# Folding a row norm into a weight matrix, interleaving VectorE chains, a third mask buffer, and moved planning blocks in a graph-attention and mixture-of-experts kernel

**Profile.** The page is one execution under the profiler, slowest core; times in us unless marked ns, Lnnn a source line. Parts: engine busy times, 40 slices in busy tenths (PEclk is TensorE's granted clock), DMA queues, the critical chain, the costliest instruction groups (busy, mean ns, idle before and its releaser), DMA issues.

```text
span 519.9 us, 8563 instructions
## 1 busy us (share of the span) xinstructions
PE 374.6 (72%) x1852; PEld 284.4 (55%) x1852; DVE 289.7 (56%) x1219; ACT 302.3 (58%) x697; POOL 296.6 (57%) x331
## 2 busy tenths in 40 slices
PE   1537756556567999999999928999999999980000
PEld 0436746555455675676666615666668888870000
DVE  4375777676757587676578672333222323234891
ACT  3569857575637769678666412445435566663450
POOL 5021157575747127777777777777777543333551
PEclk9976666685766999999999977999999999995555
DMA  7735341615276444465466173659966789915992
GB/s 208 226 111 173 122 132 53 204 55 165 86 252 177 139 130 134 120 204 162 136 212 185 60 234 103 197 186 323 276 198 187 200 229 269 255 44 194 343 359 84
DMA packets 84514, 92.63 MB, mean 178 GB/s; under 512 B 8792, under 2 KB 64256, under 8 KB 84464
## 3 DMA queue, kind: packets, MB, share of 16 engines
q1 hardware_dynamic: 76048, 74.69, 47.6%
q0 software_dynamic: 8416, 17.38, 9.8%
HBM read 62.30 MB, written 29.75 MB: 177 GB/s over the span
## 4 chain that ended last, share of the span: by engine, by line
PE 51%; DVE 16%; ACT 11%; issue 7%; DMA 6%; POOL 4%; DVEq 1%; ACTq 1%; SPq 1%; POOLq 0%
PE bank L1139 20%; PE bank L1124 5%; PE bank L1128 4%; DMA y_buf<-y_dram 4%; PE bank L1131 4%; PE bank L1130 4%; ACT xn L510 3%; POOL rows_dram L460 3%; PE bank L1107 3%; ACT att L554 3%; PE bank L1150 2%; PE bank L1040 2%; DVE x_all L990 2%; PE bank L1050 2%; DVE yT L934 1%
## 5 line engine op out<-in xcount | busy, mean ns | idle before, releaser
L423 POOL DMA_INDIRECT y_dram<-y_sb,dest x135 | 130.7, 968 | 80.0 <-DVE y_sb L942 33.9
L460 POOL DMA_INDIRECT rows_dram<-pay,row_i x128 | 125.2, 978 | 62.8 <-issue 36.7
L1139 PE MATMUL bank<-act_h,w_now 128*128 128x512 f32 (+2 forms) x424 | 149.1, 452 | 15.9 <-DVE yT L934 15.8
L590 ACT ACTIVATE act_h<-bank,b_cols 128x512 f32<-128x512 f32 (+2 forms) x212 | 111.0, 532 | 72.1 <-PE bank L1131 41.5
L1139 PEld LDWEIGHTS bank<-act_h,w_now 128*128 128x128 f32 x424 | 71.0, 192 | 38.3 <-DVE yT L934 20.0
L942 DVE COPY y_sb<-bank 128x512 f32<-128x512 f32 (+2 forms) x53 | 26.4, 497 | 57.6 <-PE bank L1150 57.6
L1128 PE MATMUL bank<-xT_hi,w_now 128*128 128x512 f32 x100 | 51.4, 514 | 7.9 <-issue 6.9
L934 DVE TENSOR_SCALAR yT<-bank,b_cols 128x512 f32<-128x512 f32 (+2 forms) x53 | 29.5, 556 | 45.0 <-PE bank L1139 43.9
L1124 PE MATMUL bank<-xT,w_small 128*128 128x128 f32 (+1 forms) x224 | 48.0, 312 | 0.8 <-ACT act_h L590 0.8
L1027 PE MATMUL bank<-ident,xn 128*128 128x128 f32 x64 | 14.6, 368 | 39.0 <-ACT xn L510 38.2
L1130 PE MATMUL bank<-xT_lo,w_now 128*128 128x512 f32 x100 | 41.2, 412 | 0.2 <-DVE xT_lo L915 0.2
(11 more groups left out here) (150 smaller groups left out, 715.7 us busy)
## 6 DMA issues: line engine op xcount, KB each, us to landing
w_now<-in_L_ffn_W_dram SPq DMA_DIRECT2D x53, 256.0 KB, 4.5
w_now<-w_dram SPq DMA_DIRECT2D x25, 512.0 KB, 4.1
y_buf<-y_dram SPq DMA_DIRECT2D x16, 512.0 KB, 5.3
w_small<-in_L_ffn_W_dram SPq DMA_DIRECT2D x28, 256.0 KB, 3.8
xg<-rows_dram SPq DMA_DIRECT2D x25, 260.0 KB
x_all<-in_x_dram SPq DMA_DIRECT2D x16, 256.0 KB, 4.2
adj_ring<-in_adj_dram SPq DMA_DIRECT2D x16, 256.0 KB, 3.5
w_dram<-y_sb SPq DMA_DIRECT2D x8, 512.0 KB, 3.9
```

Of the source, the lines that this page charges most:

```text
L423: pool.indirect_dma_start(y_dram, bass.IndirectOffsetOnAxis(ap=dest[:, q % DESTS, t:t + 1], axis=0), y_sb[:, q % YS, t, :], None).then_inc ...
L460: pool.indirect_dma_start(rows_dram, bass.IndirectOffsetOnAxis(ap=row_i[:, k, j * G + g:j * G + g + 1], axis=0), pay[:, j % SLOTS, g, :], ...
L590: act.activation(act_h[:, i % 2, c, 0:rows_of(i)], bank[5 + c % 2][:, 0:rows_of(i)], ACT.Gelu, bias=column(b1_cols, which_expert, c)).then ...
L1139: pe.matmul(bank[7][:, 0:rows_of(q)], w2_now[:, q % W2S, c * P:(c + 1) * P], act_h[:, q % 2, c, 0:rows_of(q)], start=c == 0, stop=c == C - ...
```

**Starting point.**

| what | value |
|---|---|
| median of 3 runs | 521.45 us (520.65 to 522.63) |
| profiled execution: time, span | 521.62 us, 519.9 us |
| PE / DVE / ACT / POOL busy, share of the span | 72% / 56% / 58% / 57% |
| ACT busy in 40 to 60 us | 18.25 of 20 us |
| PE busy in 40 to 60, 180 to 200, 300 to 320, 320 to 340 us | 14.36, 19.05, 8.33, 20.00 us |
| granted TensorE clock in the same stretches | 0.67, 1.00, 0.66, 1.00 |
| POOL busy in 200 to 220 us, in 280 to 300 us | 15.36, 15.49 us |
| row scatters (L460) | 128, mean 978 ns, about 1.27 us from start to start |

**Computes.**

```python
# x (64, 128, 128), adj (64, 128, 128) of 0 and 1, W (128, 128), a (256, 1)
def reference(...):
    x = x + gnn(layernorm(x), adj, W, a)
    x = x + ffn(layernorm(x), Wg, bg, W1, b1, W2, b2)

def gnn(input, adj, W, a):
    h = input @ W
    s = einsum('bnf,f->bn', h, a[:128, 0] + a[128:, 0])
    e = leaky_relu(s, 0.2)[:, :, None]
    att = softmax(where(adj > 0, e, -9e15), axis=2)
    return elu(einsum('bij,bjf->bif', att, h))

def ffn(x, Wg, bg, W1, b1, W2, b2):          # 8 experts, hidden size 512
    gate_logits = xf @ Wg + bg
    top_w, top_i = top_k(gate_logits, 2)
    top_w = softmax(top_w)
    # each token: sum over its 2 experts of top_w * (gelu(x @ W1[e] + b1[e]) @ W2[e] + b2[e])
```

**Change tried.**

- The first norm is not applied to x any more. x itself is turned and multiplied by a weight matrix whose columns had their means taken off (one more small matmul at the start, with identity minus 1/128), and ScalarE multiplies by each row's 1/std where it copies h out of PSUM: four operations with a scale in place of two without.
- `choose` becomes a generator. In the zone its operations are issued one at a time between those of the mask, the ELU and the second norm's statistics; what is left runs at the end of the step.
- The mask has three buffers in place of two.
- The last three `plan` calls stand one each in the first three turns of the third loop, in place of ahead of it.

```diff
-        mask = sb("mask", [P, 2, G, N])
+        MASKS = 3
+        mask = sb("mask", [P, MASKS, G, N])
...
+            pool.tensor_scalar(centre[:], ident[:], -1.0 / D, None, ALU.add).then_inc(centre_made, 1)
...
-            def normalise(j):
-                if 0 <= j < NB:
-                    act.wait_ge(back_made, j + 1)
-                    wait(act, xT_done, j - 1)
-                    for g in range(G):
-                        last = act.activation(xn[:, j % 2, g, :], x_all[:, j * G + g, :], ACT.Identity,
-                                              bias=back[:, j % 2, 0, g:g + 1], scale=rstd[:, j % 2, 0, g:g + 1])
-                    last.then_inc(normed, 1)
...
@@ copy_h
-                    act.activation(flat(h_sb[:, j % 2, 0:3]), bank[5 if j + 1 < ZONE else 0][:, 0:3 * (D + 1)], ACT.Copy)
-                    act.activation(h_sb[:, j % 2, 3], bank[7 if j + 1 < ZONE else 2][:, 0:D + 1], ACT.Copy).then_inc(h_copied, 1)
+                    act.wait_ge(back_made, j + 1)
+                    home, other = (5, 7) if j + 1 < ZONE else (0, 2)
+                    for g in range(G):
+                        source = bank[other][:, 0:D + 1] if g == 3 else bank[home][:, g * (D + 1):(g + 1) * (D + 1)]
+                        last = act.activation(h_sb[:, j % 2, g], source, ACT.Copy, scale=rstd[:, j % 2, 0, g:g + 1])
+                    last.then_inc(h_copied, 1)
...
@@ choose
-                link(dve.tensor_reduce(first[:, k, 0:m], source, AX.X, ALU.max))
+                yield from linked(dve.tensor_reduce(first[:, k, 0:m], source, AX.X, ALU.max))
...
+            def linked(instruction):
+                done[0] += 1
+                mark = done[0]
+                instruction.then_inc(route, 1)
+                yield
+                dve.wait_ge(route, mark)
...
+            def further(chain):
+                next(chain, None)
...
@@ make_mask
-                    wait(dve, att_done, j0 - 1)
+                    wait(dve, att_done, j0 - MASKS + 1)
...
@@ back_part
                     dve.tensor_reduce(edges...)
+                    further(chain)
...
                     for g in range(G):
+                        further(chain)
                         last = dve.bn_stats(stats2[:, g, :], x_all[:, j3 * G + g, :])
...
                     for g in range(G):
+                        further(chain)
                         last = dve.bn_aggr(mv[:, t % 2, 1, g, :], stats2[:, g, :])
...
@@ zone loop of VectorE
+                n = group_ending(t - 5)
+                chain = choice(n)
                 front(t)
                 copy_logits(t - 5)
                 elu_low(t - 3)
+                further(chain)
+                further(chain)
                 make_mask(t)
+                further(chain)
                 elu_high(t - 3)
-                back_part(t)
-                n = group_ending(t - 5)
+                back_part(t, chain)
+                for _ in chain:
+                    pass
                 if n is not None:
-                    dve.wait_ge(logit_copied, t - 4)
-                    choose(n, 0)
-                    choose(n, 1)
                     place(n)
...
-            plan_after(len(GROUPS) - 1)
-            plan(len(PHASES) - 2)
-            plan(len(PHASES) - 1)
             for i in range(AFTER, NQ + 2):
                 add_bias(i - 2)
                 if i + 1 < NQ:
                     turned_low(i + 1)
                     find_dest(i + 1)
                 copy_y(i - 2)
+                if i - AFTER < 3:
+                    plan(len(PHASES) - 3 + i - AFTER)
...
@@ turn_x of TensorE
-                    pe.wait_ge(normed, j + 1)
+                    pe.wait_ge(x_in[j % XS], j // XS * 16 + 16)
```

More of the change, by code:

```diff
@@ L100, in gat_moe @@
         x_all = sb("x_all", [P, B, D])
-        mask = sb("mask", [P, 2, G, N])
-        xn = sb("xn", [P, 2, G, D])
+        MASKS = 3
+        mask = sb("mask", [P, MASKS, G, N])
+        centre = sb("centre", [P, P])
+        w_centred = sb("w_centred", [P, D + 1])
         RING = 3
         adj_ring = sb("adj_ring", [P, RING, G, N])
-        xnT = sb("xnT", [P, G, N])
+        xT_here = sb("xT_here", [P, G, N])
         h_sb = sb("h_sb", [P, 2, G, D + 1])
@@ L208, in gat_moe @@
         pad_step, spare_out, pad_made, pads_out = sem("pad_step"), sem("spare_out"), sem("pad_made"), sem("pads_out")
-        a_summed, wT_done, wT_copied, ws_done, ws_copied = (
-            sem("a_summed"), sem("wT_done"), sem("wT_copied"), sem("ws_done"), sem("ws_copied"))
+        a_summed, wT_done, wT_copied, ws_done, ws_copied, wc_done, wc_copied, centre_made = (
+            sem("a_summed"), sem("wT_done"), sem("wT_copied"), sem("ws_done"), sem("ws_copied"),
+            sem("wc_done"), sem("wc_copied"), sem("centre_made"))
         w_high, w_low = sem("w_high"), sem("w_low")
@@ L213, in gat_moe @@
         log_made, guess_made, newton_step, back_made = sem("log_made"), sem("guess_made"), sem("newton_step"), sem("back_made")
-        normed, normed2 = sem("normed"), sem("normed2")
+        normed2 = sem("normed2")
         xT_done, xT_copied = sem("xT_done"), sem("xT_copied")
@@ L393, in _ @@
                                pattern=[[-1, P]], channel_multiplier=1).then_inc(ident_made, 1)
+            pool.wait_ge(ident_made, 1)
+            pool.tensor_scalar(centre[:], ident[:], -1.0 / D, None, ALU.add).then_inc(centre_made, 1)
             pool.memset(eps[:], EPS)
@@ L477, in _ @@
             act.activation(w_gat_s[:, D:D + 1], bank[1][:, 0:1], ACT.Copy).then_inc(ws_copied, 1)
+            act.wait_ge(wc_done, 1)
+            act.activation(w_centred[:], bank[1][:, 128:128 + D + 1], ACT.Copy).then_inc(wc_copied, 1)
             act.wait_ge(tables_made, 1)
@@ L517, in copy_xT @@
                     wait(act, h_done, j)
-                    act.activation(flat(xnT), bank[0][:], ACT.Copy).then_inc(xT_copied, 1)
+                    act.activation(flat(xT_here), bank[0][:], ACT.Copy).then_inc(xT_copied, 1)
             def normalise2(j):
@@ L553, in scale_mask @@
                     for g in range(G):
-                        last = act.activation(att[:, g, :], mask[:, j % 2, g, :], ACT.Identity, bias=att_b[:, g:g + 1],
+                        last = act.activation(att[:, g, :], mask[:, j % MASKS, g, :], ACT.Identity, bias=att_b[:, g:g + 1],
                                               scale=att_a[:, g:g + 1])
@@ L559, in _ @@
                 exps(t)
-                normalise(t - 1)
                 scale_mask(t - 2)
@@ L656, in choose @@
                 source = logits[:, graphs] if k == 0 else work[:, 1, 0:m]
-                link(dve.tensor_reduce(first[:, k, 0:m], source, AX.X, ALU.max))
[L658 to L661, removed]
+                yield from linked(dve.tensor_reduce(first[:, k, 0:m], source, AX.X, ALU.max))
+                yield from linked(dve.tensor_tensor(work[:, 0, 0:m], source, over_experts(first[:, k, 0:m]), ALU.is_ge))
+                yield from linked(dve.tensor_tensor(work[:, 0, 0:m], work[:, 0, 0:m], rev_all, ALU.mult))
+                yield from linked(dve.tensor_reduce(key[:, k, 0:m], work[:, 0, 0:m], AX.X, ALU.max))
+                yield from linked(dve.tensor_tensor(chosen[:, k, 0:m], over_experts(key[:, k, 0:m]), rev_all, ALU.is_equal))
                 if k == 0:
-                    link(dve.scalar_tensor_tensor(work[:, 1, 0:m], chosen[:, 0, 0:m], LOW, logits[:, graphs],
+                    yield from linked(dve.scalar_tensor_tensor(work[:, 1, 0:m], chosen[:, 0, 0:m], LOW, logits[:, graphs],
                                                   ALU.mult, ALU.add))
@@ L667, in choose @@
                     before = (GROUPS[n - 1][1] - GROUPS[n - 1][0]) * G
-                    link(dve.tensor_copy(member[:, :, 0:1], upto[:, :, before:before + 1]))
-                link(dve.tensor_tensor(member[:, :, 1:m + 1], chosen[:, 0, 0:m].rearrange("p b e -> p e b"),
+                    yield from linked(dve.tensor_copy(member[:, :, 0:1], upto[:, :, before:before + 1]))
+                yield from linked(dve.tensor_tensor(member[:, :, 1:m + 1], chosen[:, 0, 0:m].rearrange("p b e -> p e b"),
                                        chosen[:, 1, 0:m].rearrange("p b e -> p e b"), ALU.add))
@@ L676, in choose, with choice @@
                 last.then_inc(scanned, 1)
+            def choice(n):
+                if n is not None:
+                    dve.wait_ge(logit_copied, GROUPS[n][1])
+                    yield from choose(n, 0)
+                    yield from choose(n, 1)
+            def further(chain):
+                next(chain, None)
             def place(n):
@@ L799, in scale_mask @@
                     for g in range(G):
-                        last = dve.tensor_scalar(att[:, g, :], mask[:, j2 % 2, g, :], att_a[:, g:g + 1], att_b[:, g:g + 1],
+                        last = dve.tensor_scalar(att[:, g, :], mask[:, j2 % MASKS, g, :], att_a[:, g:g + 1], att_b[:, g:g + 1],
                                                  ALU.mult, ALU.add)
```

(20 more changed lines are left out.)

**After the run.** Change in run time: -4.1%.

| | before | after |
|---|---|---|
| median | 522.04 us | 501.41 us (497.71 to 502.0) |
| ratio, 95% interval | | 0.9594 (0.9542 to 0.9645) |
| profiled execution: time, span | 521.62, 519.9 us | 501.51, 499.8 us |
| mean granted TensorE clock | 0.846 | 0.867 |

A forecast was written before the change was run, and what follows sets the result against it. Prediction took the ScalarE-VectorE loop to bound zone steps, GpSimd's row scatters the first quad, and nearly full TensorE and GpSimd the second loop. Gains of 11 + 1 + 4 = 16 us gave 505.5 us, range 498 to 514.

The forecast's parts named there:

- An ordinary step of the zone wins 0.3 us, with a copy of h of 1.6 us: Zone: mask scaling starts about 1 us earlier, h copy grows from 0.76 to 1.6 us; net 0.3 us a step, 3 in all.
- Nothing at the start: Start of the zone, first batch: the forecast sum of 11 + 1 + 4 us named no separate gain here.
- Each step with a choice wins 3.5 to 4 us: Zone, t = 6, 8, 10: third mask removes a 2.1 us wait, 12 of 14 hidden choice links give about 2 us.
- GpSimd's 48 scatters bound the gain ahead of the first quad at 12 us; 11 taken: Before first quad: 48 scatters at 1.27 us, 61 us, starting near 62 us, let rows land at most 12 us earlier.
- 1 us in the second loop: Second loop: TensorE 95% busy and GpSimd nearly full, so only 1 us is won.
- The plans: 9 us lost before, 6 left, 4 won: Near 301 us: three 3.8 us plans cost TensorE about 9 us; spread, each outlasts its pause by about 2 us.
- The strongest way to slower: Zone: choice links and longer h copy delay 13 steps by 0.85 us each, nothing won elsewhere, 532 us; chance of slower 0.06.

**Why the prediction was right, and where its terms were off.**

Faster was forecast, 505.5 us in a range of 498 to 514; the median is 501.4 us. Forecast were 16 us, measured 20.6. The mechanisms named were the right ones in the main; one term is missing, and the largest was held down by a bound that did not hold.

**The main cause is the folded norm.** With the fold alone the kernel before took 508.6 us, 13.1 less; with the norm put back into the changed kernel it took 510.8 us, 9.4 more. The three plans spread over three quads alone brought 5.1 us (516.6 us); put back into one block they cost the changed kernel 5.6 us (507.0 us). Interleaved choice and third mask bring the least on top of these: 501.4 us with them, and 521.7 − 13.1 − 5.1 = 503.5 us would be had without them if the other two add up. Taken away one at a time they cost 1.2 us (the choice serial) and 1.7 us (two masks) by the medians, 4.0 and 2.7 by the ratios to the kernel before timed beside them, whose intervals overlap with the changed kernel's. They are not worth nothing by themselves: ahead of the first quad choice and masks without the fold won 7.3 us, the fold without them 10.8.

- **An ordinary step of the zone wins 0.3 us, with a copy of h of 1.6 us.** Too small. From t = 2 to t = 6 a step of the first loop went from 9.32 to 8.74 us, 0.6 us less. The 1.65 us of the norm had delayed the scaling of the mask, which now starts when its factors are made. The copy of h in four pieces takes 1.12 us, not 1.6: a piece takes 0.37 us and the next starts about 0.25 us behind it, where the norm's four, from which the price was taken, took 0.48 us each, 0.39 us apart.
- **Nothing at the start.** This is a step that failed. The first batch had waited for its statistics, its norm and then its turning, one behind the other. Now x is turned (from 8.9 us) while the factors from its statistics are still being made (10.7 to 11.1 us), and the attention factors of the first batch are ready at 16.2 us in place of 19.7. Those 3.5 us were in no term of the sum. The kernel with the norm put back has them at 19.8 us again.
- **Each step with a choice wins 3.5 to 4 us.** Near in size: t = 6, 8 and 10 went from 14.5, 17.8 and 16.4 us to 10.9, 14.4 and 13.4, so 3.6, 3.3 and 3.0 less. Wrong in part as to why: mask wait and hidden links had the whole of it. The fold alone takes 2.3 us from each of the last two of these steps; with the norm put back they are as short as with it (14.4 and 13.3 us). The mask wait alone is worth little once the rest is there, though it falls from 23.6 us in the zone to none. And the prediction did not name what stands longest in the last two steps: one small operation of VectorE, held up while GpSimd subtracts, in the chain of waits of the kernel before:

```profile
89.32 3.37 DVE member L669
...
115.97 2.03 DVE member L669
```

It takes 0.27 us elsewhere. GpSimd's next scatter waited for the work behind it. By the lengths, an estimate, 3.09 + 1.75 = 4.8 us of GpSimd's two pauses of 3.6 and 3.4 us come from this. In every kernel with the fold, or with choice and masks, VectorE is further on when GpSimd comes to these subtractions, little or nothing is left to do behind them, and the pause is 0.2 to 0.9 us. No run takes the hold-up away alone.
- **GpSimd's 48 scatters bound the gain ahead of the first quad at 12 us; 11 taken.** The mechanism was right: in the kernel after, the chain of waits runs on GpSimd from 60 to 125 us. The bound was not, and this is the step that cost the sum most. Nor does it follow from its own numbers: a choice begun near 62 us and 61 us of scatters leave 20 us ahead of the 143.2 us at which the rows had landed, not 12. The 48th scatter starts 16.0 us earlier: 9.3 because the first pair is placed at 59.6 us in place of 68.9, and 6.7 because the scatters with what comes between them take 64.8 us, where they took 71.5. The first quad begins 15.2 us earlier. GpSimd's own pace, which no part of the change touches, is why the parts don't add: 10.8 us by the fold alone, 7.3 by choice and masks alone, 14.1 to 15.2 together.
- **1 us in the second loop.** From the first matmul of quad 0 to that of quad 16 (a quad is 512 rows of expert work) it took 151.8 us before, 149.15 after. The other kernels took 148.5 to 151.5, so about 1 of the 2.7 us is within what executions differ by. What won the rest wasn't isolated.
- **The plans: 9 us lost before, 6 left, 4 won.** The won part is near: 5.1 us alone, 2.7 in the two traces before and after. The loss before was mis-sized: from quad 16 to quad 20 it took 42.4 us, 14 more than four quads at 7.1 us, since TensorE waited 11.7 us through all three plans and then ran its first matmuls at a granted clock of 0.60. The 2 us by which a spread plan outlasts the pause are right for the first two, 9.1 to 9.2 us a turn; but in some executions the clock falls behind that wait too, and the turn takes 11 us. The third plan costs more, a turn of 10.4 us at full clock: yT comes 1.3 us behind the plan's last operation, where the program also loads expert numbers into registers, and TensorE waits 3.1 us. So 7.6 us are left with no fall of the clock (choice serial) and 11.3 in the changed kernel's trace, not 6.

Sum: 15.2 + 2.7 + 2.7 us by the two traces, against 11 + 1 + 4 forecast. The under-count is the start of the zone and the ordinary steps, which the bound of 12 us had no room for. The median lies 4.1 us below the forecast; that it is inside the range is owed to the range's 7.5 us on that side. The 4 us for the plans came out near partly by luck, since the loss before and the loss left were both put too low.

The strongest way to slower, a longer copy of h and the choice's links that delay every step while nothing else is won, did not come: the copy grew by 0.4 us and the removal of the norm gave more than that.

**What to carry to other kernels.**

A scaling by row can be moved behind the matmul, into the copy out of PSUM that is made anyway; look then not only at the operation saved but at what no longer waits for the statistics, above all in the first step, where nothing else overlaps. Where several parts of a change feed one serial engine, price them by when that engine starts and by its pauses: the first adds up, the second can be won only once. A block of small VectorE operations is hidden only if it is shorter than the pause it is put into; otherwise it costs the rest of its length at every place, and perhaps TensorE's clock. And before a long step is priced by its number of links, look for one link in it that takes more than ten times its usual time: here it was 3.36 us in place of 0.27.

**What the runs showed of the hardware that was not expected.**

**A short wait may or may not cost TensorE's clock.** In the kernel after, TensorE had been at 1.00 (2.4 GHz) and was idle for 1.91 us before 293.7 us; in the next 4.4 us the granted clock was 0.66, between its two levels. With the choice run as one serial chain and all else of the change kept, the same place followed a wait of 1.79 us, and the clock stayed 1.00. The same matmul in the two stretches, with its length:

```profile
296.03 0.63 PE L1157 MATMUL bank<-xT_hi,w_now 128*128 128x512 f32 x1
```

```profile
298.57 0.39 PE L1154 MATMUL bank<-xT_hi,w_now 128*128 128x512 f32 x1
```

The length of the wait doesn't decide it alone. In the same trace of the kernel after, a longer wait left the clock at 1.00 in the 3.3 us that followed:

```profile
316.79 1.13 PE L1165 MATMUL bank<-act_h,w_now 128*128 128x512 f32 x2 [3.06 <-DVE yT L958]
```

With two mask buffers in place of three a wait of 3.06 us at the same place was followed by 0.50 over 4.2 us. In all traces with spread plans, the six waits of 1.66 to 1.85 us left the clock at 1.00, the four of 1.91 to 1.99 us did not, and of the five of 3.06 to 3.15 us two did and three did not. The two falls are worth about 3.7 us between quad 16 and quad 20, and the changed kernel's executions range over 4.3 us (497.7 to 502.0). The quickest has the highest mean clock, 0.870 against 0.865 to 0.867; that the range comes from falls at this place is not shown, since only one execution of it has a trace.

**Small VectorE operations were held up until GpSimd operations had ended.** The timeline of the kernel before, at t = 8:

```profile
87.31 0.22 DVE L661 TENSOR_TENSOR chosen<-key,rev 128x64 f32<-128x64 f32 x1
...
89.32 3.36 DVE L669 TENSOR_TENSOR member<-chosen 128x64 f32<-128x64 f32 x1
89.93 1.27 POOL L438 TENSOR_TENSOR y_sb<-y_sb 128x512 fp32r<-128x512 f32 x1
...
91.28 1.26 POOL L438 TENSOR_TENSOR y_sb<-y_sb 128x512 fp32r<-128x512 f32 x1
```

`member`, which adds two tensors in SBUF, took 3.36 us and ended at 92.68, just behind two subtractions of GpSimd that ended at 92.54. In the kernel after it took 0.28 us at t = 6, with GpSimd idle, and `picked`, the product of two tensors in SBUF, took 0.29 us beside a scatter (78.44). With the fold alone `picked` met the same two subtractions and took 1.92 us:

```profile
84.75 1.92 DVE L707 TENSOR_TENSOR picked<-chosen,seat 128x128 f32<-128x128 f32 x1
85.10 0.20 POOL L452 COPY pay<-token 128x4 f32<-128x4 f32 x1
85.25 1.26 POOL L443 TENSOR_TENSOR y_sb<-y_sb 128x512 fp32r<-128x512 f32 x1
```

The Trainium skill, page "SBUF — State Buffer", section "SBUF: two separate sides", says that VectorE, when it reads two tensors from SBUF, and a GpSimd operation that reads SBUF take a shared pair of ports under an exclusive lock, and that the other one blocks until the whole operation is over. The ends of these operations agree with it: each delayed one ended 0.14 to 0.16 us behind GpSimd's. The start of `member` does not by itself: it began at 89.32, 0.6 us before the first subtraction, while GpSimd's last scatter (88.93 to 89.91) ran, and it stayed held up across both subtractions. Nor is it only operations with two inputs. With two mask buffers `row_i`, a copy with one input, met the same two subtractions (81.21 to 83.82 us) and took 3.30 us; elsewhere it takes 0.17:

```profile
80.56 3.30 DVE L710 CAST row_i<-row 128x16 int32<-128x16 f32 x1
```

Some operation of VectorE ends within 0.2 us behind these subtractions at t = 8 in every kernel here, in the changed one too (82.90 behind 82.86). So the change does not miss the collision; it takes away the work that VectorE, and behind it GpSimd, still had to wait for afterwards.
